# Slice stage of a graph network with sliced attention: sums of the tile before ahead of maximum and difference

### Which function is being tuned?

```python
x_mid = (x @ W_x + b_x).reshape(B, N, H, D).transpose(0, 2, 1, 3)
slice_weights = softmax((x_mid @ W_slice + b_slice) / temp, axis=-1)
slice_norm = slice_weights.sum(axis=2)
slice_token = einsum('bhnc,bhng->bhgc', fx_mid, slice_weights)
slice_token = slice_token / (slice_norm[..., None] + 1e-05)
```

### Which lines change?

In each pass the sum and reciprocal of tile p-1 come ahead of the maximum and difference of tile p. The pass of the last tile had that order already, and the normalisation stays at the end of the pass.

```diff
             for p in range(T + 1):
-                if p == LAST:
+                if p >= 1:
                     sums(p - 1)
                 if p < T:
                     softmax(p)
-                if p >= 1 and p != LAST:
-                    sums(p - 1)
                 if p + 3 < T:
                     normed(p + 3)
```

### Where does the old version spend its time?

One profiled execution on the slowest core, in us unless ns is written; L12 is line 12 of the kernel. 1 busy time (PEld: TensorE's weight loads), 2 busy tenths in 40 slices (PEclk: granted clock), 3 DMA queues, 4 the chain that ended last, 5 costly groups with the idle time before them and its releaser, 6 DMA issues.

```text
span 655.1 us, 13556 instructions
## 1 busy us (share of the span) xinstructions
PE 599.1 (91%) x3806; PEld 442.1 (67%) x3806; DVE 368.5 (56%) x1031; ACT 279.2 (43%) x627; POOL 157.8 (24%) x225
## 2 busy tenths in 40 slices
PE   3988988999999999999999999999993899998892
PEld 2776877677777777777777666666661566666892
DVE  3759977786576666667522143323345777775331
ACT  2334656776676676666633010101012666653100
POOL 3182200001011011011012011011105688872241
PEclk9879999999999999999999999999996999999997
DMA  6323352201111111111117631133114565654362
GB/s 147 88 74 99 89 71 56 69 10 39 34 48 39 34 47 39 31 47 40 33 47 186 162 86 53 50 94 94 51 44 130 121 109 111 105 96 103 99 201 62
DMA packets 66968, 51.37 MB, mean 78 GB/s; under 512 B 35509, under 2 KB 62992, under 8 KB 66859
## 3 DMA queue, kind: packets, MB, share of 16 engines
q1 hardware_dynamic: 60555, 36.29, 23.1%
q0 software_dynamic: 6368, 14.51, 8.6%
HBM read 27.63 MB, written 16.54 MB: 67 GB/s over the span
## 4 chain that ended last, share of the span: by engine, by line
PE 75%; DVE 6%; issue 6%; POOL 5%; DMA 2%; SPq 2%; ACT 1%; DVEq 0%; POOLq 0%; ACTq 0%
PE ps L892 41%; PE ps L810 6%; PE ps L796 6%; PE ps L802 6%; PE ps L830 6%; PE ps L1154 5%; POOL adj L748 3%; POOL adj L733 2%; DMA work<-in_x 1%; PE ps L786 1%; PE ps L1041 1%; SPq L399 1%; DMA adj<-x_scratch 1%; PE ps L846 1%; DVE adj L1774 1%
## 5 line engine op out<-in xcount | busy, mean ns | idle before, releaser
L892 PE MATMUL ps<-y,adj 125*125 125x512 f16 x1250 | 302.0, 379 | 1.8 <-ACT adj L1215 1.8
L892 PEld LDWEIGHTS ps<-y,adj 125*125 (+1 forms) x1250 | 160.5, 136 | 76.8 <-ACT adj L1215 2.0
L1215 ACT ACTIVATE adj<-ps 128x500 f16<-128x500 f32 (+1 forms) x156 | 117.6, 757 | 58.2 <-PE ps L830 57.4
L1628 DVE SCALAR_TENSOR_TENSOR work<-ps,rcnt,work 125x256 f32<-125x256 f32 x100 | 48.2, 482 | 88.2 <-PE ps L892 63.2
L1459 DVE TENSOR_TENSOR work<-work,low_t 128x512 f16<-128x512 f16 x157 | 66.0, 420 | 23.9 <-PE ps L830 21.9
L1245 ACT ACTIVATE ps<-work 125x256 f32<-125x256 f32 x50 | 20.3, 407 | 124.1 <-DVE work L1628 124.1
L687 POOL DMA_DIRECT2D y_scratch<-work x24 | 12.9, 537 | 245.6 <-DVE work L1427 245.6
L830 PEld LDWEIGHTS ps<-work 128*128 128x128 f16 x628 | 49.4, 98 | 29.7 <-DVE work L1460 0.7
L1460 DVE TENSOR_TENSOR work<-work,key_t 128x500 f16<-128x500 f16 x157 | 64.7, 412 | 0.0
L830 PE MATMUL ps<-work 128*128 128x125 f16 x628 | 62.3, 221 | 0.1
L810 PE MATMUL ps<-wl,work 128*125 128x256 f32 x200 | 54.3, 395 | 5.0 <-DVE y L1427 4.5
(11 more groups left out here) (207 smaller groups left out, 692.7 us busy)
## 6 DMA issues: line engine op xcount, KB each, us to landing
work<-in_x SPq DMA_DIRECT2D x50, 112.0 KB
work<-xr_scratch SPq DMA_DIRECT2D x50, 112.0 KB
adj<-x_scratch SPq DMA_DIRECT2D x50, 112.0 KB
xr_scratch<-work POOLq DMA_DIRECT2D x25, 125.0 KB, 2.3
x_scratch<-work POOLq DMA_DIRECT2D x25, 125.0 KB, 2.2
out<-adj POOLq DMA_DIRECT2D x25, 125.0 KB, 2.3
y_scratch<-work POOLq DMA_DIRECT2D x24, 125.0 KB, 2.2
xr_scratch<-work SPq DMA_DIRECT2D x25, 112.0 KB
```

The costliest lines, as they stand in the source:

```text
L892: last = pe.matmul(ps[0:TN, j % AGG_BANKS[k], :], adj[0:TN, t, bass.ds(TN * n, TN)], y[0:TN, t, :], start=(t == 0), stop=(t == LAST))
L1215: act.activation(adj[:, :, bass.ds(g * SUB * D5, SUB * D5)].rearrange("p s (q d) -> p q s d", q=SUB), ps[:, BANK[q % GC], 0:SUB * KEYS].re ...
L1628: last = dve.scalar_tensor_tensor(out=o, in0=ps[0:TN, j % AGG_BANKS[k], half * C:(half + 1) * C], scalar=rcnt[0:TN, bass.ds(n, 1)], in1=o, ...
```

### How long did it take before?

| what | value |
|---|---|
| time, median of 3 runs | 660.94 us (659.1 to 663.8) |
| the profiled execution: its own time, its span | 657.09 us, 655.1 us |
| DVE maximum (L1766), difference (L1769) | 0.69 us each |
| DVE sum (L1774), product (L1775), reciprocal (L1776) | 0.68, 0.17, 0.20 us |
| DVE normalisation (L1758) | 0.38 us |
| POOL quotient (L741), weight lows (L748), row lows (L733) | 1.11, 1.15, 0.67 us |
| ACT exponential (L1333), row highs (L1339) | 0.63, 0.42 us |
| starts of the maximum in three passes | 540.62, 543.82, 547.59 us |
| start of the reciprocal between the last two | 546.07 us |
| four-column tensor_scalar after the stage (L1821) | 0.16 us |

### Faster or slower?

Slower: a run takes 0.95% more time than it did.

The changed kernel takes 667.20 us (median of 13 runs, 664.32 to 672.72) against 661.67 us for the kernel before in 13 runs beside it: a ratio of 1.0095, 95% interval 1.007 to 1.012. It is slower by about 6 us.

The account below looks back on a forecast made before the run. The prediction took a ring of DVE, POOL and PE to set the pass at 3.49 us; a held normalisation would add 0.48 us over some 20 passes, plus 9.6 us, giving 670 us, 8 times in 10 between 655.5 and 675 us.

Parts of the forecast that it names:

- a ring: Slice stage, 3.49 us a pass: DVE's reciprocal, POOL's quotient and low halves, PE's logits, for which DVE waited 1.03 us.
- PE's 3.20 us: Slice stage: PE's own time a pass, to which the pass would fall once freed of the waits among DVE, POOL and PE.
- Two operations do not run beside POOL: Slice stage: DVE's normalisation, asked for at 1.46 us, waits for POOL's low halves until about 2.5 and ends at 2.8.
- one long product and one five-column operation: Evidence on DVE: eight-column product 0.56 us instead of 0.17; five-column tensor_scalar beside memsets 0.40 us, against 0.16 for four columns.
- The other side that the prediction named: Normalisation not held: 23 passes fall to 3.20 to 3.25 us, kernel 655 us; faster by over 1% had 0.07.
- The knock-on through the row lows: After the normalisation, ScalarE's copy (0.42 us) and POOL's row_lows (0.67) run to 3.9; the sums' product, ready at 3.4, waits.
- The per-pass term: Slice stage: next reciprocal at 3.97 us, 0.48 us more a pass, times some 20 passes with a normalisation: plus 9.6 us.

### Why was the prediction right in its main mechanism and large in its size?

The prediction was 670 us, 655.5 to 675 us in 8 cases of 10; 667.20 us were measured. Its chances leaned to slower by over 1% (0.57); the measured 0.95% lies just inside the 1%, which had 0.36.

**The main cause.** The new order makes the pass longer because DVE's normalisation of the rows of a later tile is now issued while POOL is making the low halves of the weights, and stands until that instruction has ended: 1.19 us in place of 0.38. Four runs show it. With the normalisation moved to where POOL is idle it took 0.38 us and the pass fell from 3.85 to 3.60 us; with POOL's instruction cut in two, the normalisation took 0.70 us, a pass 3.36 us and the kernel 657.75 us; with the normalisation left out, a pass took 3.27 us in the new order and 3.43 in the old, so that the order alone would have shortened it. The hold and what follows from it cost 0.58 us a pass (3.85 against 3.27), the new order without them gains 0.21 (3.27 against the 3.47 of before), and 0.38 us a pass is what is left.

**What set the pass before, and what the change frees: half right.** The prediction said that a ring, in which PE waits for POOL's low halves, DVE for PE's logits and POOL for DVE's reciprocal, set 3.49 us a pass, that the new order takes the sums out of it, and that PE's 3.20 us would then be the bound. The ring did go: in the full passes DVE no longer waits for logits, for which it had waited 0.46 and 1.03 us in turn. But what took its place is DVE's own line of maximum, difference, the wait for the exponential, sum and product, 3.27 us where no normalisation lies in it. This line has 0.69 us of waiting for the exponential, which was not in the prediction; the trace before shows it only at the last tile (0.69 us), whose pass had the new order. In the changed kernel the held normalisation covers that wait, so this step did not enter the forecast time, and what PE alone would allow was not measured.

**Two operations do not run beside POOL: right.** The prediction said that DVE's normalisation and its product of sums stand while a POOL instruction runs. That rested on one long product and one five-column operation, and the normalisation itself had not been seen beside a working POOL. Of the stage's 22 normalisations 20 were held (1.02 to 1.19 us); the first two, issued while POOL was idle, took 0.41 and 0.40 us. The hold came by the instruction and at the place that was forecast: the normalisation is issued 0.11 us after the low halves have begun, where the forecast had 1.46 against 1.35 us. The Trainium skill, page "SBUF — State Buffer", section "SBUF: two separate sides", has the pair of ports that DVE and GpSimd share as an exclusive lock, kept for the whole instruction by whichever began first, and blocking the other; of DVE's operations it names those in a two-port mode, and those with two SBUF inputs where POOL's instruction reads SBUF. The stage's traces agree: the hold ends 0.14 to 0.15 us after POOL's instruction, whether that takes 1.16 us (the normalisation then takes 1.19) or 0.67 (it takes 0.70). One hold ahead of the stage lasted longer than one instruction; the last section has it. The page "VectorE: DVE Perf Modes" of the Trainium skill, section "Mode 2×_2P — use both read ports for one tensor", has fp32 `tensor_scalar` between SBUF tiles read through both ports, which would make it one of the operations concerned; the ports themselves show in no run here. The other side that the prediction named, a normalisation that is not held and a kernel of 655 us, did not come; with the normalisation left out altogether the new order took 656.23 us.

**The knock-on through the row lows: right.** The prediction had the late normalisation delay ACT's 16-bit copy of the rows (the row highs), then POOL's remainder to it (the row lows), and these hold the product of sums. The held normalisation makes ACT's row highs late, POOL then stands 0.68 us before the row lows, and these hold the product, 0.60 in place of 0.17 us. Against the new order without the normalisation, the 0.58 us more of a pass are 0.33 us from the difference to the sum (1.71 against 1.38 us) and 0.25 us from the sum to the reciprocal (1.34 against 1.09 us). No run took the product's hold away by itself. But in the kernel without the normalisation the last two passes have no row lows: the product then takes 0.17 us in place of 0.33, and the pass 3.10 to 3.11 us in place of 3.27.

**The size: the step that was too large.** The rise was put at 0.48 us a pass (3.97 against 3.49) for 20 passes, 9.6 us. It is 3.85 - 3.47 = 0.38 us for 17 passes, 6.39 us, with 1.03 us more in the first four and 0.65 us given back in the last three, of which only one has a normalisation. That the passes without one gain by the new order was not in the sum. The per-pass term missed because the normalisation was reckoned to need 0.3 us after its release and to end 2.8 us after the reciprocal; it needs 0.14 us and ends at 2.59. The quotient is also shorter, 1.04 in place of 1.11 us, where the normalisation no longer overlaps its start. Of these 0.21 us, 0.09 are lost again on the way through the row highs and row lows, which take 1.26 us to the next reciprocal where 1.17 were forecast; so it comes at 3.85, not 3.97 us.

### What carries over to other kernels?

Before an operation of DVE is moved, look at what POOL is doing at the place where it will land: a short `tensor_scalar` or an eight-column `tensor_tensor` can cost as much as what is left of POOL's instruction (here 1.19 us in place of 0.38, and 0.60 in place of 0.17), and the profile books that time as DVE's busy time, not as waiting. Look then for who needs the late result, since here 0.25 of the 0.58 us a pass were lost behind it. Where such a meeting can't be avoided, shorter POOL instructions can shorten the hold: two halves cost POOL 0.23 us more and gave the pass 0.49 us back. Read the trace afterwards, as the next section has a case in which DVE did not get in between POOL's instructions.

### What was not expected of the hardware?

In the slice stage a held DVE operation gets in between two POOL instructions that stand back to back: in the kernel whose low halves of the weights are made by two instructions, with the second half in line right behind the first, the normalisation was finished 0.15 us after the first half's end, and the second half took 0.72 us in place of 0.67. This is not always so. In the same trace, ahead of the stage, a normalisation stood through the row lows and nine memsets behind them:

```profile
502.16 0.67 POOL L733 TENSOR_TENSOR adj<-adj 125x256 f16<-125x256 f32 x1 [2.34 <-ACT adj L1341]
502.22 3.45 DVE L1760 TENSOR_SCALAR adj<-adj,work 125x256 f32<-125x256 f32 x1 [0.59 <-DMA adj<-x_scratch]
...
502.77 2.61 POOL L755 MEMSET adj<- 128x512 f32 x8
...
505.32 0.20 POOL L756 MEMSET adj<- 128x128 f32 x1
```

It took 3.45 us and ended 0.15 us after the ninth memset. What decides whether DVE gets in is not shown by any run here.

Unheld the normalisation takes 0.38 us; after a hold it is recorded as ending 0.14 to 0.15 us behind POOL's instruction. Whether part of it was done before, or POOL lets go ahead of its recorded end, these traces do not tell.
